# Three weight centrings on VectorE, and GpSimd waiting for the first route chain, in a gated attention and expert block

### What does this kernel compute?

```python
x = x + jnp.tanh(g_xattn[0]) * xattn(_layernorm(x), ctx_1024, Wq, bq, Wkv, bkv, Wout, bout)  # 16 heads of 8
x = x + jnp.tanh(g_ffn[0]) * ffn(_layernorm(x), Wg, W1, b1, Wo, bo)

def ffn(x, Wg, W1, b1, Wo, bo):                 # E = 8 experts, H = 256
    gate_scores = jax.nn.softmax(jnp.einsum('btd,ed->bte', x, Wg), axis=-1)
    topk_val, topk_idx = jax.lax.top_k(gate_scores, 2)
    topk_val = topk_val / (topk_val.sum(axis=-1, keepdims=True) + 1e-9)
    comb = (jax.nn.one_hot(topk_idx, E) * topk_val[..., None]).sum(axis=-2)
    for e in range(E):
        a, b = jnp.split(jnp.einsum('btd,hd->bth', x, W1[e]) + b1[e], 2, axis=-1)
        out = out + (jnp.einsum('bth,dh->btd', a * jax.nn.sigmoid(b), Wo) + bo) * comb[..., e:e + 1]
    return out
```

### What was edited?

VectorE gets a centring of its own for experts 5, 6 and 7, at the end of slots 2, 3 and 4; GpSimd centres experts 0 to 4. ScalarE makes the high part of expert 6 in slot 4 instead of slot 5. GpSimd makes the low part of expert 5 in slot 4 instead of slot 5, and waits, before the low parts of experts 6 and 7 in slot 5, for all eight stages of the first route chain.

```diff
@@ constants
+        POOL_CENTRED = 5
@@ GpSimd, slots
-                if 0 <= i < NE - 2:
+                if 0 <= i < POOL_CENTRED - 2:
                     w1_centred(i + 2)
-                for e in {0: (0,), 1: (1,), 2: (2,), 3: (3,), 4: (4,), 5: (5, 6, 7)}.get(i, ()):
+                if i == FIRST_PAIR_SLOT:
+                    pool.wait_ge(dve_routed, ROUTE_STAGES)
+                for e in {0: (0,), 1: (1,), 2: (2,), 3: (3,), 4: (4, 5), 5: (6, 7)}.get(i, ()):
                     w1_low(e)
@@ ScalarE
             def w1_high(e):
-                act.wait_ge(pool_w1_centred, e + 1)
+                if e < POOL_CENTRED:
+                    act.wait_ge(pool_w1_centred, e + 1)
+                else:
+                    act.wait_ge(dve_w1_centred, e + 1 - POOL_CENTRED)
                 nc.scalar.copy(w_hi[:, e, :], w1[:, e, :]).then_inc(act_w1_high, 1)
...
                     router_exp(0)
-                    w1_high(NE - 2)
                     w1_high(NE - 1)
...
-                for e in {0: (0, 1), 1: (2,), 2: (3,), 3: (4,), 4: (5,)}.get(i, ()):
+                for e in {0: (0, 1), 1: (2,), 2: (3,), 3: (4,), 4: (5, 6)}.get(i, ()):
                     w1_high(e)
@@ VectorE
+            def w1_centred(e):
+                dve.wait_ge(w1_loaded[e // 2], 32)
+                nc.vector.tensor_tensor(w1[:, e, :], w1[:, e, :], w1l[:, e, :],
+                                        ALU.subtract).then_inc(dve_w1_centred, 1)
...
                 if 3 <= i <= FIRST_PAIR_SLOT:
                     attended(i - 1)
+                if 2 <= i < FIRST_PAIR_SLOT:
+                    w1_centred(i + 3)
```

More of the change, by code:

```diff
@@ L178, in flamingo_gated_block @@
         dve_chain = sem("dve_chain")
+        dve_w1_centred = sem("dve_w1_centred")
         dve_idle_zeroed = sem("dve_idle_zeroed")
```

### Where does the old version spend its time?

One profiled execution on the slowest core, in us unless ns is written; L12 is line 12 of the kernel. 1 busy time (PEld: TensorE's weight loads), 2 busy tenths in 40 slices (PEclk: granted clock), 3 DMA queues, 4 the chain that ended last, 5 costly groups with the idle time before them and its releaser, 6 DMA issues.

```text
span 128.6 us, 2753 instructions
## 1 busy us (share of the span) xinstructions
PE 114.3 (89%) x944; PEld 83.3 (65%) x950; DVE 90.6 (70%) x258; ACT 67.3 (52%) x147; POOL 80.4 (63%) x98
## 2 busy tenths in 40 slices
PE   6987899799999999749999779998989996999982
PEld 2463466366576768536887567876777784888881
DVE  6658699537877877995434677776889888676830
ACT  4755627587656677661562982443533433343520
POOL 8679973069688595948700539489580697665600
PEclk9999999999999999996557999999999999999999
DMA  4998582796810000000000000000000000000000
GB/s 103 344 357 303 203 246 109 302 269 261 280 55 3 0 8 0 3 5 0 3 0 0 0 5 0 0 3 0 0 20 20 25 3 20 0 20 0 23 20 20
DMA packets 6221, 9.76 MB, mean 76 GB/s; under 512 B 704, under 2 KB 3904, under 8 KB 6208
## 3 DMA queue, kind: packets, MB, share of 16 engines
q1 hardware_dynamic: 5920, 9.07, 21.1%
q10 hardware_dynamic: 288, 0.52, 1.3%
HBM read 5.85 MB, written 0.52 MB: 50 GB/s over the span
## 4 chain that ended last, share of the span: by engine, by line
PE 55%; DVE 21%; issue 9%; POOL 5%; ACT 4%; SPq 2%; DMA 2%; DVEq 0%; POOLq 0%; ACTq 0%
PE ps L1100 9%; PE ps L975 7%; PE ps L1058 7%; PE ps L1060 6%; PE ps L1059 6%; PE ps L1002 5%; DVE gl L774 4%; DVE neg_max L682 4%; POOL gacc L393 3%; PE ps L1023 2%; SPq L283 2%; DVE eq L739 2%; DMA q_stack<-q_lo 2%; PE ps L1073 1%; PE ps L945 1%
## 5 line engine op out<-in xcount | busy, mean ns | idle before, releaser
L393 POOL TENSOR_TENSOR gacc<-gacc,gl 128x256 f32<-128x256 f32 x38 | 28.8, 759 | 18.7 <-DVE gl L774 14.9
L774 DVE SCALAR_TENSOR_TENSOR gl<-ps,comb,sig 128x256 f32<-128x256 f32 x56 | 24.5, 478 | 10.7 <-ACT sig L533 5.7
L1058 PE MATMUL ps<-w_hi,q_hi 128*128 128x512 f32 x64 | 28.1, 440 | 1.9 <-DVE gl L774 1.9
L533 ACT ACTIVATE sig<-ps 128x512 f32<-128x512 f32 (+1 forms) x27 | 15.7, 583 | 25.5 <-PE ps L1060 22.8
L1060 PE MATMUL ps<-w_hi,q_lo 128*128 128x512 f32 x64 | 26.0, 405 | 0.0
L1059 PE MATMUL ps<-w_lo,q_hi 128*128 128x512 f32 x64 | 25.8, 402 | 0.0
L682 DVE TENSOR_REDUCE neg_max<-ps 128x8 f32<-128x1024 f32 x16 | 19.4, 1223 | 7.4 <-PE ps L945 7.3
L474 ACT ACTIVATE probs<-ps 128x1024 f32<-128x1024 f32 x16 | 16.4, 1023 | 5.6 <-PE ps L975 5.5
L1100 PE MATMUL ps<-idle 128*128 128x512 bf16 x56 | 16.0, 413 | 2.3 <-DVE idle L797 1.2
L1058 PEld LDWEIGHTS ps<-w_hi,q_hi 128*128 128x128 f32 x64 | 12.5, 195 | 3.9 <-DVE gl L774 2.1
L1060 PEld LDWEIGHTS ps<-w_hi,q_lo 128*128 128x128 f32 x64 | 12.4, 194 | 2.9
(11 more groups left out here) (116 smaller groups left out, 191.2 us busy)
## 6 DMA issues: line engine op xcount, KB each, us to landing
w<-in_w1t SPq DMA_DIRECT2D x4, 512.0 KB, 4.6
w1l<-in_w1s SPq DMA_DIRECT2D x4, 512.0 KB, 5.6
cts<-in_ctx ACTq DMA_DIRECT2D x2, 256.0 KB, 3.6
k_stack<-k_hi SPq DMA_DIRECT2D x4, 128.0 KB, 2.7
q_stack<-q_hi SPq DMA_DIRECT2D x4, 128.0 KB, 2.4
k_stack<-k_hi SPq DMA_DIRECT2D x2, 256.0 KB, 2.4
q_stack<-q_hi SPq DMA_DIRECT2D x2, 256.0 KB, 2.5
out<-y SPq DMA_DIRECT2D x8, 64.0 KB, 1.5
```

The costliest lines, as they stand in the source:

```text
L393: nc.gpsimd.tensor_tensor(gacc[:, t % 2, :], gacc[:, t % 2, :], gl[:, e - 1, :], ALU.add).then_inc(pool_experts_added, 1)
L533: nc.scalar.activation(sig[:, n % 3, e[0]:e[1], :], ps[:, b + e[0]:b + e[1], HH:H2], ACT.Sigmoid).then_inc(act_sigmoids, 1)
L774: nc.vector.scalar_tensor_tensor(dst, ps[:, pair_bank(n) + e % 2, 0:HH], comb[:, t, e:e + 1], sig[:, n % 3, e % 2, :], ALU.mult, ALU.mult) ...
L1058: mm(o, x_hi[:, t, :], w_hi[:, e, :], start=True, stop=False)
```

### How fast was the old version?

| what | value |
|---|---|
| median of 3 timed runs | 132.18 us (130.5 to 135.16) |
| profiled execution: time, span | 130.69 us, 128.6 us |
| TensorE, VectorE, ScalarE, GpSimd busy | 114.3, 90.6, 67.3, 80.4 us |
| the chain that ended last | TensorE 55%, VectorE 21%, issue 9%, GpSimd 5% |
| TensorE busy, tenths in 40 slices | 6987899799999999749999779998989996999982 |
| TensorE's granted clock, tenths in 40 slices | 9999999999999999996557999999999999999999 |
| centring on GpSimd (L353), 8 of 128x512 | 1280 ns each |
| low part on GpSimd (L358), 8 of 128x512 | 1280 ns each |
| gated product on VectorE (L774), 56 of 128x256 | 478 ns each |
| matmul of a pair on the chain at 81.59 us | 0.23 us |

### Did it help?

Change in run time: -3.6%.

The changed kernel takes 126.55 us (median of four runs, 125.84 to 127.28) where the kernel before took 131.76 us (median of four runs, 130.5 to 135.16): a ratio of 0.9635, 95% interval 0.9515 to 0.9756. Ratios compare the runs without those far above the fastest of their kernel (here that of 135.16 us is left out), so they are not the quotients of the medians. The profiled execution takes 125.87 us, with a span of 124.1 us (before 130.69 and 128.6).

The account below looks back on a forecast made before the run. The prediction took the kernel, where the change acts, to be bound by VectorE's first route chain. It summed 132.2 - 3.3 (third pair) + 1.2 (centrings) - 3 (clock) = 127.1 us and predicted 127.0 us, range 123.5 to 131.0.

Parts of the forecast that it names:

- the four blocked steps: VectorE's first route chain: four two-number-per-partition steps fall from 5.01 to 0.64 us, ending the chain about 4.4 us earlier.
- mutual exclusion: VectorE's first route chain beside GpSimd: the two engines shut each other out when both work from SBUF.
- What then holds the third pair: TensorE's third pair: held by the attention projection behind ScalarE's second sigmoids, a gain of 3.3 us.
- ScalarE's first sigmoids: ScalarE, no longer waiting for GpSimd's last centring: ready at about 52.5 us, holding nothing up.
- The absolute moment: Start of TensorE's third pair: about 54.9 instead of 58.19 us.
- The centrings on VectorE: Three centrings, 0.9 us each, perhaps waiting out a GpSimd pass: 0.4 us lost per slot, 1.2 us in all.
- the strongest rival: VectorE centrings push maxima over 1 us in three slots, gaps lower the clock earlier: 134 us; slower overall given 0.07.
- the dip behind the gap: TensorE's lower clock after the gap before 58.19 us: probably stays away, about 4 us gone, 3 counted.
- the forecast sum: Whole kernel: 132.2 - 3.3 + 1.2 - 3 = 127.1 us; about 130 with the dip left.

### Why was the prediction right?

The main cause is the one that was forecast. GpSimd's bulk passes over the weights stood in the way of VectorE's first route chain (the small steps that make the experts' weights for tiles 0 and 1); with the last passes held back or moved, the chain fell from 6.08 to 1.64 us, and TensorE's third pair of experts came 3.27 us sooner after the chain's start. With that the long gap in TensorE's work was gone, and with it the low clock behind it, which had cost 3.77 us in the profiled execution. With GpSimd's wait put in alone the kernel already took 126.21 us against 130.39 us, and the pair came 2.21 us sooner.

*The chain.* Forecast: the four blocked steps go from 5.01 to 0.64 us, the chain ends 4.4 us earlier. Measured: 5.01 to 0.56 us, and 4.44 us. (The two comparisons among them hold 16 numbers a partition, not two as the forecast says; they were blocked all the same.) The mechanism, mutual exclusion, was only read from the trace then; it is shown now. With the wait alone, which leaves one GpSimd pass beside the chain, one step was blocked (1.31 us); with the centrings moved and no wait, which leaves two passes, two were (1.25 us, and one of a pair that took 1.23 us); with those two passes made one of double length, one step took 2.27 us. The Trainium skill's page "SBUF — State Buffer", section "SBUF: two separate sides", states that GpSimd and VectorE share a port pair as an exclusive lock held for a whole instruction; a VectorE operation takes part in it when it runs in a 2-port performance mode, or when it has two SBUF inputs and the GpSimd operation reads SBUF. For steps with two inputs the traces agree (2.27 us beside the pass of double length, 0.15 to 0.26 us without a pass); a cast with one input was blocked too, and no run shows in which mode it ran.

*What then holds the third pair.* Forecast: the attention projection behind ScalarE's second sigmoids, for a gain of 3.3 us and not the full 4.4. Measured: 3.27 us, and the pair follows the projection. That ScalarE's first sigmoids would hold nothing up once it no longer waited for GpSimd's last centring was right as well, and that part has a price of its own: with the wait alone ScalarE still lost 1.36 us to that centring, and the pair came 1.06 us later than with the whole change. The absolute moment, 57.42 us instead of the forecast 54.9, is 2.5 us later because slot 0 began 1.75 us later and the centrings cost 0.75 us.

*The centrings on VectorE.* Forecast: 0.9 us each plus a wait, 0.4 us lost in each of three slots, 1.2 us in all. Measured: about 0.55 us of work and 1.0 us of waiting each, but 0.75 us lost in all. Counted from the first maxima of slot 0, the maxima behind the three centrings are late by 1.16, 1.20 and 1.24 us, and the second maxima of slots 3 and 4 by only 0.53 and 0.58 us: idle time and filler matmuls take most of it back in each slot. That is also why the strongest rival (maxima pushed by over 1 us in three slots, new gaps and an earlier low clock, 134 us) did not come about: the pushes were there, but they did not add up. The term was too large by 0.45 us.

*The clock.* Forecast: the dip behind the gap stays away, for 3 us. Measured: 3.77 us in the profiled executions (68.42 to 64.65 us from the third pair to the end). The link to the gap is shown: seven filler matmuls in the gap of the kernel before, with the chain as slow as ever, kept the mean granted clock at 0.986 or more in ten of ten runs, where seven of 14 runs of the kernel before had 0.935 to 0.947; from the third pair to the end it then took 64.77 us. The Trainium skill's "TensorE: Matmul & The Clock Gate", section "What's actually happening", says that the clock is set by how busy TensorE has been recently. These traces agree: TensorE lost the clock behind a stretch in which it was busy for 2.38 of 5 us, and kept it when seven more matmuls ran there.

*What was not forecast.* Every run of the change has a short dip somewhere (clock 0.984 to 0.986). In the profiled execution it lies in the front, where two groups of matmuls take 0.81 us longer each (1.94 against 1.13 us, 1.84 against 1.03 us), most of the 1.75 us by which slot 0 starts later; in a second trace of the same kernel it lay at 72 to 75 us and cost 1.46 us. The start of slot 0 varies without a dip too, from 21.47 to 23.01 us in the six other traces. The sum of the profiled executions is then 0.75 - 3.27 - 3.77 + 1.75 = -4.54 us, the whole of the fall from 126.61 to 122.07 us. That the forecast sum (127.1 us against 126.55) came out so close is in part luck, for it holds errors that nearly cancelled: the clock gave 0.77 us more and the centrings took 0.45 us less than was counted, and the front's 1.75 us, which nobody counted, took that back.

*How much is the change at equal clock.* 3.27 - 0.75 = 2.52 us, about 2%. The wait alone gives 2.21 us of it, for no price in the slots ahead; moving the centrings as well adds 1.06 us at the pair and costs 0.75 us, which leaves 0.31 us. The measured times do not show that small gain: the wait alone took 126.21 us, 124.67 at the lowest, and the change 126.55 and 126.87 us, 125.84 at the lowest. Runs with a granted clock of 1.000 throughout took 127.5 to 128.44 us in the kernel before (three runs) and 124.67 and 124.94 us with the wait alone; the change has none to compare. By this reckoning the rest of the measured 5.2 us comes through the clock, in those runs of the kernel before in which it fell (13 of 21 runs).

*Left open.* Why the short dip of the change stands in the front in one execution and far behind in another, and whether the change causes it, was not settled. All eight runs of the change have it; without the wait three of four runs had a clock of 1.000, and some runs of the kernel before and with the gap filled have 0.97 to 0.99 too.

### What carries over to other kernels?

A chain of tiny VectorE steps should be looked at beside GpSimd's timeline: if steps of 128x2 last as long as a GpSimd pass, the remedy is to hold the pass back until the chain is through, which alone gave most of the gain here. Bulk passes that can be done where VectorE and TensorE have slack can cost much less than their length (three of 1.6 us cost 0.75 us in all), but what they buy has to be weighed against that: here 1.06 us, on another engine's path. A gap in TensorE's work should be priced with the clock behind it, run by run, since the same gap brought it down in some executions and not in others.

### What did the runs show of the hardware?

The exclusion works in turns: beside four GpSimd passes of 1.25 to 1.31 us back to back, the kernel before had four VectorE steps in a row blocked for about one pass each (1.26 us, 2.45 us for two, 1.30 us). Where a short step stood between two blocked ones, it got through between two passes (0.15 to 0.17 us). It goes both ways: a GpSimd pass of 1.27 us took 1.72 us behind a VectorE centring of 128x512.

Not only steps with two inputs wait. A cast of 128x4 integers, with one input, took 1.25 us beside a pass with the centrings moved and no wait, 1.31 us with the wait alone, and 0.16 us without a pass in the changed kernel. With the gap filled and the chain left as it was, a reciprocal inside a run of passes took 0.17 us, and the product right behind it 1.00 us.
